# Prefill issue moved to GpSimd, expert choice moved behind the maxima, expert loop by pairs of pages with rings of 36

### What is the reference?

```python
def reference(x, Wq, bq, Wk, bk, Wv, bv, gamma, expert_sel, keys, values):
    def conv(x):                                  # x: (8, 256, 48, 48)
        q = einsum('bchw,oc->bohw', x, Wq) + bq   # 32 channels
        k = einsum('bchw,oc->bohw', x, Wk) + bk   # 32 channels
        v = einsum('bchw,oc->bohw', x, Wv) + bv   # 256 channels
        energy_H = einsum('bchw,bcjw->bhwj', q, k)
        energy_W = einsum('bchw,bchj->bhwj', q, k)
        att = softmax(concatenate([energy_H, energy_W], -1), -1)
        att_H, att_W = att[..., :48], att[..., 48:]
        return gamma * (einsum('bcjw,bhwj->bchw', v, att_H) + einsum('bchj,bhwj->bchw', v, att_W))
    def ffn(x):                                   # x: (8, 2304, 256)
        sel = sigmoid(x @ expert_sel.T)           # 32 experts
        sel_val, sel_idx = top_k(sel, 2)
        w = zeros(T, E).at[arange(T)[:, None], sel_idx].add(sel_val)
        h = relu(einsum('td,edh->teh', x, keys))  # 64 hidden units
        return einsum('teh,te,ehv->tv', h, w, values)
    x = x + conv(ln_channels(x, eps=1e-6))
    t = tokens(x)
    return images(t + ffn(ln_tokens(t, eps=1e-5)))
```

### What was edited?

The prefill is issued by GpSimd after the first image's rstd, in 18 stores that each fill 18 pages (before: by ScalarE, in 27 stores of 12 pages). Places that hold no token send their output to one of 36 x 128 rows behind the real ones. VectorE chooses the experts after the negated maxima are out, not between the scores, and TensorE ranks them after the shifted scores and the first transpose, not ahead of the shifted scores. The gate's scratch lies in R, not in Z, so R's load waits for the slots. ScalarE waits for sent rows by thirds. In the expert loop, the rings of pages and outputs hold 36; TensorE and ScalarE go by pairs of pages, one PSUM bank for the transposes of a pair, one for its hidden units, and the outputs rotate over four banks.

```diff
--- before.py
+++ after.py
@@ -41,7 +41,8 @@
-    UN = 12
+    UN = 36
+    FILLS = -(-NPAGE // TPB)
@@ -121,7 +122,7 @@
-        gate_at = Z[:, 0, :].rearrange("p (m t e) -> p m t e", t=TPB, e=E)
+        gate_at = R[:].rearrange("p (m t e) -> p m t e", t=TPB, e=E)
@@ -290,6 +291,9 @@
+                if both:
+                    sp.wait_ge(slot_ready, i)
+                    sp.sem_inc(sp_passed, 1)
@@ -315,8 +319,8 @@
-            iota(x2t[:, 0:UN, C], [[1, UN]], base=NA, channel_multiplier=UN, **small).then_inc(tails_set, 1)
-            ms(x2t[:, 0:UN, C + 3], -1.0).then_inc(tails_set, 1)
+            iota(x2t[:, :, C], [[1, TPB]], base=NA, channel_multiplier=TPB, **small).then_inc(tails_set, 1)
+            ms(x2t[:, :, C + 3], -1.0).then_inc(tails_set, 1)
@@ -341,11 +345,25 @@
                     for k in range(TOPK):
                         nc.gpsimd.indirect_dma_start(
                             out=slots_d, out_offset=bass.IndirectOffsetOnAxis(ap=slot[:, t, k:k + 1], axis=0),
-                            in_=x2t[:, t, :], in_offset=None).then_inc(row_sent, 16)
+                            in_=x2t[:, t, :], in_offset=None).then_inc(row_sent[t // THIRD], 16)
+            def prefill():
+                pool.wait_ge(tails_set, 2)
+                pool.wait_ge(x_loaded[1], 16)
+                for half in range(2):
+                    if half:
+                        pool.wait_ge(prefilled, 16 * (FILLS // 2))
+                        iota(x2t[:, :, C], [[1, TPB]], base=NA + TPB * PAGE, channel_multiplier=TPB, **small).then_inc(tails_set, 1)
+                        pool.wait_ge(tails_set, 3)
+                    for f in range(half, FILLS, 2):
+                        pool.dma_start(slots_d[f * TPB * PAGE:(f + 1) * TPB * PAGE, :].rearrange("(p g) n -> p (g n)", p=P),
+                                       x2t[:].rearrange("p g n -> p (g n)")).then_inc(prefilled, 16)
             def front(i, p, both):
                 pool.wait_ge(var_ready, i + 1)
                 nc.gpsimd.tensor_tensor(sv[0][:, 3, :], sv[0][:, 2, :], mhalf[:], ALU.pow).then_inc(rstd_ready, 1)
+                if not both:
+                    prefill()
                 if both:
                     second(i - 1)
@@ -358,7 +376,8 @@
-            pool.wait_ge(row_sent, B * SENT)
+            for q in range(3):
+                pool.wait_ge(row_sent[q], B * SENT)
@@ -524,8 +543,6 @@
-                if both:
-                    rank(i - 1)
@@ -568,7 +585,9 @@
                 pe.wait_ge(xc_ready, i + 1)
                 turn(0, 0)
                 if both:
+                    rank(i - 1)
+                turn(0, 1)
+                if both:
                     pe.wait_ge(rank_used, i)
                 for o in range(2):
@@ -605,13 +624,7 @@
-            act.wait_ge(tails_set, 2)
...
-            for p in range(2):
-                act.wait_ge(x_loaded[p], 16)
-            for g in range(0, NPAGE, UN):
-                act.dma_start(slots_d[g * PAGE:(g + UN) * PAGE, :].rearrange("(p g) n -> p (g n)", p=P),
-                              x2t[:, 0:UN, :].rearrange("p g n -> p (g n)")).then_inc(prefilled, 16)
@@ -621,9 +634,9 @@
-                else:
-                    act.wait_ge(row_sent, i * SENT)
...
+                    if k % 3 == 0 and not (isinstance(i, int) and i == 0):
+                        act.wait_ge(row_sent[k // 3], i * SENT)
@@ -675,9 +688,7 @@
-                if both:
-                    act.wait_ge(slot_ready, i)
+                keep(0, 1)
@@ -687,7 +698,7 @@
-                        if n + 1 < NCH:
+                        if n + 1 < NCH and (o, n) != (0, 0):
@@ -911,15 +923,9 @@
-                    if both and n == 3:
-                        choose_top(i - 1, g)
-                    if both and n == 4:
-                        choose_index(i - 1, g)
...
-                    if both and k == NCH - 1:
-                        choose_hits(i - 1, g)
@@ -933,6 +939,9 @@
                 dve.wait_ge(nm_hi, i + 1)
                 stt(NM[:, 1].bitcast(F32R), MX[:], -1.0, NM[:, 0], ALU.mult, ALU.subtract).then_inc(nm_ready, 1)
                 if both:
+                    choose_top(i - 1, g)
+                    choose_index(i - 1, g)
+                    choose_hits(i - 1, g)
                     place(i - 1, g)
                 dve.wait_ge(sums_kept, i + 1)
@@ -981,25 +990,27 @@
-        XR = 4
+        RIN = NT // PAGE * TOPK // PG
+        XP = 3
+        AHEAD = 3
...
-        assert UN == PG * RING and UN % XR == 0 and RP % UN == 0 and NPAGE % PG == 0 and RP >= E
+        assert UN == PG * RING and RP == PG * RIN and RP % UN == 0 and NPAGE % PG == 0 and RP >= E
...
-        pages_in = sb("pages_in", [P, RING, PG, ROW])
-        xT = sb("xT", [P, XR, CH, P])
-        key = sb("key", [P, XR, CH + 1, HID])
-        hT = sb("hT", [P, XR, P])
+        pages_in = sb("pages_in", [P, RIN, PG, ROW])
+        xT = sb("xT", [P, XP, 2, CH, P])
+        key = sb("key", [P, XP, 2, CH + 1, HID])
+        hT = sb("hT", [P, XP, 2, P])
...
-        second = sb("second", [P, RING, PG])
-        part = sb("part", [P, RING, 2, PG])
-        weight = sb("weight", [P, RING, PG])
+        second = sb("second", [P, RIN, PG])
+        part = sb("part", [P, RIN, 2, PG])
+        weight = sb("weight", [P, RIN, PG])
@@ -1059,25 +1070,33 @@
+            def all_sent(j):
+                for u in range(UN):
+                    sp.wait_ge(y_sent[u], sends(j, 0))
+                sp.sem_inc(sp_passed, 1)
...
-                groups = pages // PG
-                for q in range(groups):
-                    if q >= RING or not (isinstance(j, int) and j == 0):
-                        sp.wait_ge(y_kept, j * RP + (q * PG + PG - UN))
+                for q in range(pages // PG):
+                    if not (isinstance(j, int) and j == 0):
+                        sp.wait_ge(y_kept, (j - 1) * RP + (q * PG + PG))
...
-                    sp.dma_start(pages_in[:, q % RING], d.rearrange("(p g) n -> p g n", p=P)).then_inc(pages_loaded[q % RING], 16)
-                    if b is not None and q >= RING:
-                        if q == RING:
-                            for u in range(UN):
-                                sp.wait_ge(y_sent[u], sends(j, 0))
-                            sp.sem_inc(sp_passed, 1)
-                        load_chunk(b, q - RING, isinstance(b, int) and b == 0)
-                if b is not None:
-                    for c in range(max(groups - RING, 0), CK):
-                        load_chunk(b, c, isinstance(b, int) and b == 0)
-            rounds(sp, turn)
+                    sp.dma_start(pages_in[:, q], d.rearrange("(p g) n -> p g n", p=P)).then_inc(pages_loaded[q], 16)
+                    if b is not None and q < CK:
+                        if q == 0:
+                            all_sent(j - 1)
+                        load_chunk(b, q, isinstance(b, int) and b == 0)
+            turn(0, RP, None)
+            turn(1, RP, None)
+            turn(2, RP, None)
+            turn(3, RP, 0)
+            with sp.Fori(4, ROUNDS - 1) as j:
+                turn(j, RP, j - 3)
+            turn(ROUNDS - 1, NPAGE - RP * (ROUNDS - 1), ROUNDS - 4)
+            all_sent(ROUNDS - 1)
+            for c in range(CK):
+                load_chunk(B - 2, c, False)
@@ -1107,61 +1126,67 @@
+            def transpose(j, k):
+                if k % 2 == 0:
+                    pe.wait_ge(pages_loaded[k // 2 % RIN], (j + k // (RP // 2)) * 16 + 16)
+                for h in range(2):
+                    for c in range(CH):
+                        last = nc.tensor.transpose(bank[k % 2][:, (h * CH + c) * P:(h * CH + c + 1) * P],
+                                                   pages_in[:, k // 2 % RIN, k % 2 * 2 + h, c * P:(c + 1) * P], ident[:])
...
+            def up(j, k):
+                pe.wait_ge(page_kept, j * (RP // 2) + (k + 1))
+                for h in range(2):
+                    for c in range(CH):
+                        last = nc.tensor.matmul(bank[2 + k % 2][:, h * P:(h + 1) * P], key[:, k % (RP // 2) % XP, h, c:c + 2, :],
+                                                xT[:, k % (RP // 2) % XP, h, c, :], start=(c == 0), stop=(c == CH - 1))
...
+            def down(j, k, es):
+                pe.wait_ge(hT_kept, j * (RP // 2) + (k + 1))
+                for h in range(2):
+                    if k >= 2 or not (isinstance(j, int) and j == 0):
+                        pe.wait_ge(y_kept, j * RP + (2 * k + h - 3))
+                    nc.tensor.matmul(bank[4 + (2 * k + h) % 4][:, 0:C], hT[:, k % XP, h, :], vals_sb[:, bass.ds(es[h], 1), :],
+                                     start=True, stop=True).then_inc(y_ready, 1)
...
+                    for k in range(AHEAD):
+                        transpose(j, k)
+                        if k >= 1:
+                            up(j, k - 1)
...
+                for k in range(pages // 2):
+                    if more or k + AHEAD < pages // 2:
```

(66 more changed lines are left out.)

### What does the profiler show before the change?

One profiled execution on the slowest core, in us unless ns is written; L12 is line 12 of the kernel. 1 busy time (PEld: TensorE's weight loads), 2 busy tenths in 40 slices (PEclk: granted clock), 3 DMA queues, 4 the chain that ended last, 5 costly groups with the idle time before them and its releaser, 6 DMA issues. The chain is left out here.

```text
span 1694.2 us, 28647 instructions
## 1 busy us (share of the span) xinstructions
PE 1283.1 (76%) x9604; PEld 1103.2 (65%) x9605; DVE 882.0 (52%) x2584; ACT 678.3 (40%) x1619; POOL 661.4 (39%) x655
## 2 busy tenths in 40 slices
PE   4027978978969978969979979940499888888882
PEld 3017858858858758858858858730388777777772
DVE  4031485584584485584585584550454544545553
ACT  0043354354264254363354354300165555555551
POOL 4000012513513412513512512617177766657663
PEclk9566997987988997997987987955799999999996
DMA  5992011211212211211211201202666988889898
GB/s 199 423 421 103 29 56 46 99 57 62 83 57 71 76 56 41 105 57 51 94 56 47 99 1 62 83 10 104 160 209 216 335 303 300 324 309 341 309 322 312
DMA packets 68562, 257.88 MB, mean 152 GB/s; under 512 B 15440, under 2 KB 19888, under 8 KB 61872
## 3 DMA queue, kind: packets, MB, share of 16 engines
q1 hardware_dynamic: 28464, 114.04, 20.9%
q0 software_dynamic: 29184, 80.32, 12.7%
q10 hardware_dynamic: 10800, 62.01, 8.9%
HBM read 113.51 MB, written 142.66 MB: 151 GB/s over the span
## 5 line engine op out<-in xcount | busy, mean ns | idle before, releaser
L342 POOL DMA_INDIRECT slots_dram<-x2t,slot x288 | 284.3, 987 | 490.8 <-DVE slot L842 397.9
L1093 POOL DMA_INDIRECT y_dram<-ybuf,y_to x320 | 309.6, 967 | 178.9 <-DVE ybuf L1222 104.0
L1222 DVE SCALAR_TENSOR_TENSOR ybuf<-bank,weight,pages_in 128x256 f32<-128x256 f32 x320 | 152.1, 482 | 173.0 <-PE bank L1132 172.9
L1132 PE MATMUL bank<-vals_sb,hT 128*128 x640 | 204.3, 402 | 39.9 <-DVE ybuf L1222 18.2
L1123 PEld LDWEIGHTS bank<-xT,key 128*128 128x128 f32 x1280 | 199.4, 197 | 18.0 <-ACT xT L1159 0.5
L1123 PE MATMUL bank<-xT,key 128*128 128x128 f32 x1280 | 200.5, 281 | 0.2 <-ACT xT L1159 0.2
L490 PE MATMUL bank<-QK 98*96 98x96 f32 x384 | 67.2, 331 | 159.1 <-DVE QK L906 142.7
L564 PE MATMUL bank<-PT,XT 96*128 96x96 f32 x1536 | 182.5, 274 | 0.0
L564 PEld LDWEIGHTS bank<-PT,XT 96*128 96x128 f32 x1536 | 177.9, 192 | 0.0
L490 PEld LDWEIGHTS bank<-QK 98*96 98x96 f32 x384 | 57.0, 237 | 184.7 <-issue 103.2
L1164 ACT ACTIVATE hT<-bank 64x128 f32<-64x128 f32 x320 | 86.4, 270 | 151.2 <-PE bank L1123 149.4
(11 more groups left out here) (170 smaller groups left out, 2123.3 us busy)
## 6 DMA issues: line engine op xcount, KB each, us to landing
slots_dram<-x2t ACTq DMA_DIRECT2D x27, 1560.0 KB, 37.0
pages_in<-slots_dram SPq DMA_DIRECT2D x80, 520.0 KB
y_in<-y_dram SPq DMA_DIRECT2D x48, 768.0 KB, 8.4
XB<-in_x SPq DMA_DIRECT2D x8, 2304.0 KB, 8.3
out_dram<-o_out ACTq DMA_DIRECT2D x48, 384.0 KB, 4.4
R<-rsum_row SPq DMA_DIRECT2D x8, 1152.0 KB, 6.6
y_dram<-ybuf,y_to POOLq DMA_INDIRECT x320
slots_dram<-x2t,slot POOLq DMA_INDIRECT x288
```

What stands on the lines that cost most here:

```text
L342: nc.gpsimd.indirect_dma_start(out=slots_d, out_offset=bass.IndirectOffsetOnAxis(ap=slot[:, t, k:k + 1], axis=0), in_=x2t[:, t, :], in_off ...
L1093: nc.gpsimd.indirect_dma_start(out=y_d, out_offset=bass.IndirectOffsetOnAxis(ap=y_to[:, u % UN:u % UN + 1], axis=0), in_=ybuf[:, u % UN, : ...
L1132: nc.tensor.matmul(bank[6 + u % 2][:, 0:C], hT[:, u % XR, :], vals_sb[:, bass.ds(e, 1), :], start=True, stop=True).then_inc(y_ready, 1)
L1222: stt(ybuf[:, u % UN, :], bank[6 + u % 2][:, 0:C], weight[:, r, u % PG:u % PG + 1], pages_in[:, r, u % PG, 0:C], ALU.mult, ALU.add).then_i ...
```

### How fast was the old version?

| what | before |
|---|---|
| time, median of 3 runs (lowest to highest) | 1689.66 us (1688.88 to 1692.69) |
| time of the profiled execution | 1695.9 us |
| its span | 1694.2 us |
| busy TensorE / VectorE / ScalarE / GpSimd | 1283.1 / 882.0 / 678.3 / 661.4 us |
| data moved by DMA | 257.88 MB |
| prefill stores (27, from ScalarE's queue), median to landing | 37.0 us |
| between 1300 and 1500 us, VectorE waits for sent outputs | 30.7 us |
| between 1300 and 1500 us, TensorE waits for pages to land | 16.2 us |

### What was expected?

Three successive stretches were taken to bound the kernel: ScalarE issuing the prefill, the images' expert choice and round trip, and the expert loop's page pace. 1689.7 - 52 - 5 - 30 = 1603 us, between 1568 and 1640 us.

### Did it help?

The edit saved 5.1% of the run time.

| what | before | after |
|---|---|---|
| time, median of 3 runs (lowest to highest) | 1689.66 us (1688.88 to 1692.69) | 1605.04 us (1603.06 to 1605.82) |
| span of the profiled execution | 1694.2 us | 1604.0 us |
| busy TensorE / VectorE / ScalarE / GpSimd | 1283.1 / 882.0 / 678.3 / 661.4 us | 1253.5 / 875.2 / 650.4 / 681.9 us |
| data moved by DMA | 257.88 MB | 257.86 MB |

The ratio is 0.9493, 95% interval 0.947 to 0.9515: the kernel became 5.1% faster. TensorE runs the same number of instructions (9604) in both. Of the 90.2 us that the span became shorter, 29.6 us are busy time of TensorE and 60.6 us its idle time.

A forecast was written before the change was run, and what follows sets the result against it.

The forecast's parts named there:

- The start: Prefill stores move from ScalarE to idle GpSimd: 64 us less, 12 us of sharing DMA engines, minus 52 us.
- The images: Expert choice behind the maxima: about 5 us won, 4 us lost per image, seven times, put at minus 5 us.
- two operations of VectorE: In the expert choice that delays scores: MAX8, 1.76 us, and the index comparison, 1.43 us; one TensorE wait is 4.83 us.
- The expert loop: Page pace after chunk loading: from 1.43 to 1.33 us over some 270 pages, minus 27 us, and 3 us at the beginning.
- The 3 us at the beginning: Beginning of the expert loop: a further 3 us won, beside the 27 us from the page pace.
- the long rings: Expert loop: rings of 36 take away waits for landed pages and for sent outputs; no separate size given.
- the pairs that halve the hand-overs: Expert loop: going by pairs of pages halves the hand-overs; no separate size given.
- GpSimd's pace: Expert loop: GpSimd's own 1.25 us a page, held as near a bound as the full DMA share.
- full DMA engines: Expert loop: bytes stay, so a full DMA share would be reached at 1.27 us a page.
- The rival forecast of 1711 us: First image queues behind prefill, choice delays slots and sends, start and loop win nothing, 7 x 3 us lost; slower: 0.03.

### Why was the prediction right, and where it was off?

The kernel went from 1689.7 to 1605.0 us; 1603 us was forecast. The main cause of the outcome is that GpSimd and no longer ScalarE issues the prefill (the stores that first fill all pages in DRAM, now 18 and not 27): with that part alone the kernel took 1639.2 us against 1692.2 us, 53 us of the 85. The rest is the longer rings of the expert loop, some 26 to 30 us with single pages, and about 5 us in the images.

- **The start (forecast: 64 us won, 12 us paid for sharing the DMA engines, minus 52).** Right. ScalarE no longer stands 64 us in front of image 0, whose first scores begin 65.1 us earlier. Image 0 then takes 9.9 us longer, since its maxima go through DRAM beneath stores that fill the DMA engines at 423 GB/s, and TensorE waits 20.4 us for them, not 11.0 us. Together 55.2 us. The prefill was to end near 150 us, before its buffer is needed; it ended at about 146 us, and the first copy began at 160.3 us.
- **The images (forecast: the choice of experts behind the maxima wins 5 us an image, the rank matmuls that move lose 4 us, minus 5 us over seven images).** Seven times 5 - 4 is 7 us, so the forecast's own sum was 2 us off. Measured were 4.6 us between two profiled executions, and kernels with the same image part differ among themselves by 5.2 us (872.7 to 877.9 us); with the choice alone put back, the whole kernel took 1611.1 us. The two waits behaved as forecast: TensorE's for scores fell by 4.7 us an image, and its wait for the returned maxima grew by 4.8 us, as the rank matmuls no longer fill their trip. Those gains and losses cancel between the two kernels, and what remains is busy time of TensorE, 756.8 to 751.5 us in these seven images. The forecast left out the clock, which stays at the 1.2 GHz level through the idle trip and the shifted scores and is at the 2.4 GHz level for all of the sums. It also named two operations of VectorE, of 1.76 and 1.43 us, with a wait of 4.83 us; between the one and the other stood eighteen index searches from 501.75 to 504.73 us, and they were the last before the scores that waited. In the changed kernel that wait is 2.56 us, not gone.
- **The expert loop (forecast: 1.33 us a page, minus 27, and 3 us at its beginning).** 1.30 us a page was measured between 1230 and 1430 us, and the 320 sends took 33.2 us less, so the pace was won by more than was counted. The 3 us at the beginning were not there: in the first 70 us of sends both kernels send 56 pages, 1.25 us each, and the stretch ahead of the first send took 2.9 us longer. That stretch took between 124.1 and 129.0 us in the kernels that ran, so the 2.9 us have no cause that is shown. That both together come to 30.3 us where 30 us were forecast is luck in part.
- **What the loop was to gain from.** Two things were named, the long rings and the pairs that halve the hand-overs. Only the first holds. With single pages and long rings (36 pages and 36 outputs) the kernel took 1605.4 us against 1605.0 us. With one ring cut to 12 it took 1622.3 us (loads) or 1621.6 us (outputs). This step of the prediction, that pairs contribute, failed, without harm to the sum. Pairs with both rings at 12 were much worse, 1719.6 us: page loads held the loop (59.6% of the chain of waits from 1300 to 1360 us). That this is because TensorE asks for a pair's pages six ahead is counted from the code and not shown by a run.
- **What would bound it then.** The forecast put GpSimd's pace (1.25 us a page) and full DMA engines (1.27 us) equally near. GpSimd came first: a send takes 0.96 us in the median and the next follows 0.30 us later, and its 319.4 us of sending with 319 such gaps make up the 415.6 us measured. 13 pages were still to be sent when TensorE was done. The DMA share rose from 0.89 to between 0.91 and 0.93.
- **The rival forecast of 1711 us** (image 0 held up until the prefill has landed, sends late, nothing won in the loop) had its mechanism in the trace, 20.4 us of waiting under the prefill, but at 9.9 us net and not 64.

### What carries over to other kernels?

Look whether the engine that issues large stores is held while they queue, as ScalarE was here for 64 us: put bulk work that nobody awaits soon on an engine with nothing else to do, and price what the first small transfers beneath it will wait. Work moved behind a wait pays only if what filled that wait before still has a place that costs nothing; count both gaps. When two short rings hold a loop, lengthening one gives only part of the win (10 to 11 us of the 26 us of sends here), so lengthen both, and look at how far ahead the consumer reads before making its steps larger.

### What did the runs show of the hardware?

- ScalarE was held 63.98 us by 21 of its 27 stores, while GpSimd spent 5.01 us on issuing nine larger ones and 4.76 us on the next nine. Both ways moved 422 to 428 GB/s. GpSimd never had more than nine stores under way, since it waited for the first nine to land.
- With the DMA engines full (1.00), the two small steps of the maxima through DRAM, from 68.14 us to the first shifted score at 87.11 us, took 19.0 us; with them idle, in a later image, 5.6 us (453.98 to 459.59 us).
- TensorE was granted 0.50 under the last scores, through the 7.1 us idle and for the 8.1 us of the shifted scores; the sums after them ran at 1.00. With the rank matmuls in that gap, in the kernel before, it was granted 0.72 during them and 1.00 after them.
- An indirect send of 128 rows took 0.96 us of GpSimd in the median and the next began 0.30 us later; the data of the last one landed 2.39 us after its start.
